# Four down-projection drains moved from ScalarE to VectorE, and the attention normalisation moved ahead of one product

## The edit

Drains of the down products of tiles 0 and 1 with group 2 or 3 (pairs 17 and 19) go from ScalarE to a new VectorE routine, which writes the same scaled values to `y_part`. VectorE does pair 17 ahead of its last p subtraction and pair 19 behind it. ScalarE does pair 16 after exponential step 6 and pair 18 after step 7, and has no others behind them. GpSimd's addition of these tiles waits for both engines. `normalise_o` now comes ahead of VectorE's fifth main item, directly behind `make_h`, instead of ahead of the sixth.

```diff
--- before.py
+++ after.py
@@ -115,9 +115,17 @@
 MAIN = 2
 
 
+def scaled_by_vector(item):
+
+    kind, tile, at = item
+    return kind == "y" and tile < 2 and at >= 2
+
+
 def drained_by_vector(item):
 
     kind, tile, at = item
+    if scaled_by_vector(item):
+        return True
     if kind == "y":
         return tile >= OT - 2 or (tile > POOL_Y and at < 2)
     return 0 < at < (HT - 1 if tile in POOL_ADDS else HT)
@@ -378,6 +386,9 @@
             def add_y(tile):
                 js = [j for j in range(HT) if not drained_by_vector(("y", tile, j))]
                 pool.wait_ge(*drained(("y", tile, js[-1])))
+                if scaled_by_vector(("y", tile, HT - 1)):
+                    js = range(HT)
+                    pool.wait_ge(*drained(("y", tile, HT - 1)))
                 if tile == 0:
                     pool.wait_ge(s["ysum_zeroed"], 1)
                 else:
@@ -438,7 +449,7 @@
                 if u == MAIN:
                     add_gate_up(FIRST_Y + 1)
                 for tile in (2 * u - 4, 2 * u - 3):
-                    if u > MAIN and not drained_by_vector(("y", tile, HT - 1)):
+                    if MAIN < u < PAIRS + 1:
                         add_y(tile)
 
             pool.wait_ge(s["residual_landed"], 16)
@@ -609,14 +620,11 @@
                 nc.scalar.activation(scores_of(kp), scores_of(kp), ACT.Exp, scale=exp_scale[:, 0:1]
                                      ).then_inc(s["exp_done"], 1)
                 if kp >= KP - 2:
-                    drain_early(EARLY + kp - (KP - 2))
+                    drain_early(EARLY + 2 * (kp - (KP - 2)))
                 if kp == 5:
                     act.wait_ge(s["wo_fit_ready"], 1)
                     nc.scalar.activation(wo16[:, 0, :], wo32[:], ACT.Copy, scale=fit[:, 3:4]
                                          ).then_inc(s["wo_hi_ready"], 1)
-
-            drain_early(AHEAD - 2)
-            drain_early(AHEAD - 1)
 
             def o_hi():
 
@@ -761,6 +769,20 @@
                     scale = (gate_dq if kind == "g" else up_dq)[:, tile, at:at + 1]
                 nc.vector.scalar_tensor_tensor(dst, ffn_out(item), scale, dst, ALU.mult, ALU.add
                                                ).then_inc(s["dve_drained"], 1)
+
+            def scale_y(item):
+
+                kind, tile, at = item
+                dve.wait_ge(*produced(item))
+                if tile in POOL_ADDS:
+                    dve.wait_ge(s["gu_added"], both_added(tile))
+                nc.vector.tensor_scalar(y_part[:, tile % Y_RING, at, :], ffn_out(item),
+                                        down_dq[:, at, tile:tile + 1], None, ALU.mult
+                                        ).then_inc(s["dve_drained"], 1)
+
+            def scale_early(pair):
+                for item in early(pair):
+                    scale_y(item)
 
             def make_h(u):
                 dve.wait_ge(s["silu_done"], u + 1)
@@ -894,6 +916,8 @@
                     accumulate_early(13 + kp)
                 if kp == KP - 3:
                     accumulate_early(EARLY - 1)
+                if kp == KP - 1:
+                    scale_early(EARLY + 1)
                 dve.wait_ge(s["p_hi_ready"], kp + 1)
                 dve.wait_ge(s["exp_done"], kp + 1)
                 nc.vector.tensor_tensor(p16[:, kp % P_RING, 1], scores_of(kp),
@@ -907,6 +931,8 @@
                 if kp == 6:
                     wo_lo()
 
+            scale_early(AHEAD - 1)
+
             def normalise_o():
                 sums = o_ps[:, 0:QT * (D + 1)].rearrange("p (q e) -> p q e", e=D + 1)
                 dve.wait_ge(s["pv_product"], KP)
@@ -940,10 +966,10 @@
 
             for u in range(MAIN, len(FFN_STEPS)):
                 for n, item in enumerate(i for i in FFN_STEPS[u] if drained_by_vector(i)):
-                    if u == MAIN and n == 5:
-                        normalise_o()
                     if n == (4 if u == MAIN else 3) and u < PAIRS:
                         make_h(u - 1)
+                    if u == MAIN and n == 4:
+                        normalise_o()
                     if u == MAIN + 1 and n == 0:
                         split_o()
                     if u == u_last and n == 9:
```

## What the kernel has to compute

```python
xn = _layernorm(x, axis=-1)                       # x: (1, 2048, 512)
qkv = einsum('bsc,cf->bsf', xn, Wqkv) + bqkv      # one head, d = 128
attn = softmax(einsum('bqd,bkd->bqk', q, k) / sqrt(d))
s = einsum('bqk,bkd->bqd', attn, v) @ Wo + bo
Wg, Wu, Wd = dequant(gate), dequant(up), dequant(down)   # int4, one scale per 128 inputs; inner 1792
h = silu(xn @ Wg.T) * (xn @ Wu.T)
g = silu(h @ Wd.T)
x = x + s * g
```

## The kernel as it stood

| | |
|---|---|
| median of 3 runs | 118.54 us (118.48 to 118.70) |
| profiled execution | 118.8 us, span 117.0 us on the slowest core (115.3 to 117.0) |
| busy: PE / DVE / ACT / POOL | 98.0 / 88.8 / 81.4 / 69.5 us |
| `y_part` drains on ScalarE (L529) | 42, mean 484 ns |
| granted TensorE clock, 60 to 110 us | 1.00 |

### One profiled run, no edit

The page is one execution under the profiler, slowest core; times in us unless marked ns, Lnnn a source line. Parts: engine busy times, 40 slices in busy tenths (PEclk is TensorE's granted clock), DMA queues, the critical chain, the costliest instruction groups (busy, mean ns, idle before and its releaser), DMA issues.

```text
span 117.0 us, 2750 instructions; the slowest of 8 cores (115.3 to 117.0 us)
## 1 busy us (share of the span) xinstructions
PE 98.0 (84%) x954; PEld 80.9 (69%) x954; DVE 88.8 (76%) x222; ACT 81.4 (70%) x168; POOL 69.5 (59%) x79
## 2 busy tenths in 40 slices
PE   6940799997899999999969999997999999986500
PEld 6940588896479589678838998885887777664300
DVE  0016999999798965859937786279889999899991
ACT  3001357687556567546999999998889898969740
POOL 7004559999919607117053000899199999999781
PEclk9999555899999999999999999999999999999995
DMA  1999999999999999999600000000000000000004
GB/s 32 195 242 271 296 364 192 223 208 223 187 169 157 159 181 176 187 153 157 131 15 0 6 0 0 0 0 8 0 0 0 0 8 0 0 0 0 8 20 160
DMA packets 6286, 12.07 MB, mean 103 GB/s; under 512 B 256, under 2 KB 2944, under 8 KB 6144
## 3 DMA queue, kind: packets, MB, share of 16 engines
q0 software_dynamic: 2224, 5.51, 30.2%
q1 hardware_dynamic: 3088, 5.24, 15.7%
q10 hardware_dynamic: 960, 1.14, 4.0%
HBM read 16.87 MB, written 0.52 MB: 149 GB/s over the span
## 4 chain that ended last, share of the span: by engine, by line
PE 40%; DVE 22%; ACT 13%; DMA 10%; issue 9%; POOL 2%; ACTq 1%; DVEq 0%; POOLq 0%
PE bank L1108 18%; DMA cols<-columns 10%; PE bank L1016 7%; DVE bn L696 5%; PE bank L1043 5%; ACT y_part L529 4%; PE bank L980 4%; DVE xnT L721 3%; DVE u L762 3%; PE bank L1180 2%; DVE ysum L762 2%; PE bank L1204 2%; DVE g L762 1%; ACT g L529 1%; ACT L544 1%
## 5 line engine op out<-in xcount | busy, mean ns | idle before, releaser
L385 POOL TENSOR_TENSOR ysum<-ysum,y_part 128x1024 f32<-128x1024 f32 (+1 forms) x12 | 25.0, 2084 | 12.0 <-ACT y_part L529 11.0
L1108 PE MATMUL bank<-xnT,gate_up 128*128 128x256 f16 x224 | 30.4, 272 | 2.0 <-ACT y_part L529 0.7
L1108 PEld LDWEIGHTS bank<-xnT,gate_up 128*128 128x128 f16 x224 | 20.8, 97 | 7.0 <-DVE u L762 2.2
L762 DVE SCALAR_TENSOR_TENSOR g<-bank,gate_dq,g 128x256 f32<-128x256 f32 x37 | 17.7, 479 | 9.1 <-PE bank L1108 7.1
L529 ACT ACTIVATE y_part<-bank,down_dq 128x256 f32<-128x256 f32 x42 | 17.2, 484 | 2.2 <-PE bank L1108 2.2
L1108 PE MATMUL bank<-h,down 128*128 128x256 f16 x112 | 16.0, 272 | 2.2 <-DVE ysum L762 0.7
L762 DVE SCALAR_TENSOR_TENSOR u<-bank,up_dq,u 128x256 f32<-128x256 f32 x37 | 17.6, 475 | 0.0
L696 DVE BATCH_NORM_STATS2 bn<-x_rows 128x6 f32<-128x512 f32 x16 | 10.0, 676 | 8.3 <-DMA x_rows<-x 8.3
L980 PE MATMUL bank<-ident,x_rows 128*128 128x128 f32 x64 | 10.4, 311 | 5.9 <-POOL x_rows L326 5.2
L1016 PE MATMUL bank<-xnT,wqkv 128*128 128x256 f16 (+1 forms) x72 | 13.5, 345 | 0.5 <-DVE xnT L721 0.5
L1108 PEld LDWEIGHTS bank<-h,down 128*128 128x128 f16 x112 | 10.3, 97 | 5.1 <-DVE ysum L762 1.7
(11 more groups left out here) (119 smaller groups left out, 184.2 us busy)
## 6 DMA issues: line engine op xcount, KB each, us to landing
x_rows<-x SPq DMA_DIRECT2D x3, 1024.0 KB, 20.5
gate_up<-gate_up_q POOLq DMA_DIRECT2D x1, 2560.0 KB, 33.0
down<-down_q POOLq DMA_DIRECT2D x1, 1792.0 KB, 35.0
x_rows<-x SPq DMA_DIRECT2D x2, 512.0 KB, 9.8
gate_up<-gate_up_q POOLq DMA_DIRECT2D x1, 1024.0 KB, 19.6
wqkv<-wqkv ACTq DMA_DIRECT2D x1, 768.0 KB, 10.3
x_res<-xT SPq DMA_DIRECT2D x1, 512.0 KB, 30.3
wo<-wo SPq DMA_DIRECT2D x1, 256.0 KB, 22.9
```

The source lines that it names most:

```text
L385: nc.gpsimd.tensor_tensor(ysum[:, js[0]:], ysum[:, js[0]:], y_part[:, tile % Y_RING, js[0]:], ALU.add).then_inc(s["y_added"], 1)
L762: nc.vector.scalar_tensor_tensor(dst, ffn_out(item), scale, dst, ALU.mult, ALU.add).then_inc(s["dve_drained"], 1)
L1108: last = nc.tensor.matmul(ffn_out(item), w, moving, start=(part == 0), stop=(part == 1))
```

## A guess before measuring

The prediction took ScalarE as the limit where the change acts, with only waits able to go on TensorE. It summed 118.54 - 0.7 = 117.84 and predicted 117.85 us, range 117.35 to 118.4.

## On the chip

Faster: a run takes 0.5% less time than it did.

The median is 117.87 us (117.76 to 118.13) after 118.54 us (118.32 to 118.70), five runs each; the ratio is 0.995, 95% interval 0.993 to 0.997. That is 0.67 us less.

The account below looks back on a forecast made before the run.

Parts of the forecast that it names:

- the one term of its sum, 0.7 us: The only saving subtracted from 118.54 us: h_lo before the next down product ends near 80.0 us instead of 80.69.
- TensorE's 0.39 us wait: TensorE's wait for a drain before the first gate/up product at 73.76 us; without it that product ends near 73.97.
- ScalarE restarts 0.72 us earlier: At the gate and up columns, ScalarE restarts near 73.97 us instead of 74.69, though 1.6 us of scalings leave it.
- h_lo comes 0.7 us earlier: Silu, ScalarE's copy of h and GpSimd's h_lo behind it, at 79.53 us, all come 0.7 us earlier.
- the two savings on TensorE: Waits of 0.39 us (drain) and 0.70 us (normalisation), together 1.1 us; the next down product needs h_lo, leaving 0.7 us.
- The 0.70 us wait: TensorE's wait for the normalisation before the transpose, to be removed by normalising right behind h, at 77.4 us or sooner.
- The gain passes to the end: From the down product to 88 us TensorE's work, then VectorE and TensorE in turn; no fixed event holds them back.
- The way to a slower kernel: VectorE, on the chain from 88 us, falls behind; TensorE waits for banks; time near 118.9 us; chance of slower 0.06.

## Review

### Why the prediction was right, and where it was not

The forecast was 117.85 us for a measured 117.87, down from 118.54. The time is right; the one term of its sum, 0.7 us, and the reason given for it are not.

**Main cause.** GpSimd starts its chain 0.46 us earlier (1.61 us after the last exponential step begins, for 2.07), while ScalarE, with four drains less, no longer holds h_lo. That chain is the two additions of the first down tiles, the additions of a gate and an up column, and then h_lo, the lower half of h that the next down product needs. It could not start before the last drain of tile 0. VectorE, with idle time ahead of its last p subtraction, now does that drain before ScalarE would have come to it, and from there the lead passes along GpSimd's rows, whose only gap is 0.17 us between the first two: h_lo starts 0.48 us earlier (7.82 for 8.30), the down product 0.48 us (9.12 for 9.60), and 0.48 us are still there at the fifth instruction of h_lo's kind (31.13 for 31.61). The same drain also freed a PSUM bank, which took away TensorE's 0.39 us wait. With tile 0's drains alone moved, h_lo came as early as with all four, within 0.02 us; with tile 1's alone moved, and the normalisation too, the time was 118.59 us against 118.61. That the chain held the path was tried by shortening it: with GpSimd's second addition halved, the kernel after fell to 117.55 us. The kernel before stayed at 118.62 with the same cut, as h_lo then waited 0.20 us for ScalarE's copy of h: before the change both engines held h_lo, and the gain needed both to come earlier, ScalarE by 0.80 us and GpSimd, which sets the size of the gain, by 0.48.

**The remaining 0.17 us** are not of the path that the change acts on. VectorE pauses about 0.16 us at record 315 of its instruction stream. Before, that fell among its last additions, where VectorE sets the end; the change makes the stream longer by eight records, and no pause shows among them. With eight idle memsets added to the kernel before, nothing else moved and the last stage started 0.17 us earlier (41.49 for 41.66). The prediction had no such term. 0.48 + 0.17 = 0.65 us, and the median moved by 0.67.

Step by step:

- *ScalarE restarts 0.72 us earlier, at TensorE's pace, not 1.6 us earlier.* Right: the gate column moved from 74.69 - 71.23 = 3.46 to 73.51 - 70.86 = 2.65 us behind the last exponential step, 0.81 us, and ScalarE then waited 0.66 us for TensorE. The copy of h ended 0.80 us earlier.
- *h_lo comes 0.7 us earlier, because it follows ScalarE's copy of h.* Wrong, and the step that failed. The copy came 0.80 us earlier, h_lo only 0.48. Before, GpSimd came free at 79.53 and the copy had ended at 79.45; the prediction took the copy for the only releaser and did not ask when GpSimd itself had been free. After, the copy was done 0.40 us before h_lo started, and GpSimd's own chain held it. h_lo's row before had no idle time ahead of it: its own queue was busy up to its start.
- *Of the two savings on TensorE, 0.39 + 0.70 us, only what h_lo allows is left.* Right in kind. The 0.70 us wait went and 0.99 us appeared at the next down product. With the normalisation back in its old place the time was 117.88 us: its move was worth nothing. What h_lo allowed was 0.48 us, and not 0.7.
- *The gain passes to the end.* Right. The lead of 0.64 us that the second h_lo had (13.11 for 13.75) fell back to 0.48 by the fifth (no run singles out what took it back), and from 90 us on the stages repeat each 6.00 us as before, led by TensorE and VectorE. Of TensorE's timeline after:

```profile
90.34 1.03 PE L1134 MATMUL bank<-xnT,gate_up 128*128 128x256 f16 x8 [0.23 <-DVE u L770]
...
96.34 1.03 PE L1134 MATMUL bank<-xnT,gate_up 128*128 128x256 f16 x8 [0.23 <-DVE u L770]
```

- *The way to a slower kernel, VectorE falling behind.* It did not come. VectorE's 1.2 us of extra work went into its idle time. From 90 us on TensorE's waits for VectorE stayed within 0.01 us of what they were, but for one new wait of 0.15 us that did not take from the lead.

That the total came out is luck: a term too large by 0.2 us (0.7 for 0.48) met a gain of 0.17 us that was not in the sum.

### What to carry to other kernels

Before an engine is named as what holds an instruction, look at when the instruction's own engine came free: a row without idle time ahead of it is held by its own queue as well, and relief elsewhere ends there. When several waits stand in a row ahead of one event, removing one moves it to the next. Work taken off a busy engine pays by the one release that gets earlier, so move first the instruction that another engine's gapless chain starts from. For tenths of a microsecond, align the traces at an instruction that stands just ahead of what you compare: here eight cores agreed within 0.06 us, while the times of one kernel spread over 0.4 us.

### What the runs showed of the hardware that was not expected

VectorE paused about 0.16 us at a fixed number of its own instruction stream, record 315 counting its wait instructions: seen at the same number with 336 and with 340 records in the stream, ahead of the fifth and of the third of its ten last additions, and with no visible cost with 344, where that record is a wait instruction.

The traces also record transfers of instructions. In all eight of them and on all eight cores, one of 8192 bytes starts 0.60 to 0.94 us behind the start of VectorE's record 315, wherever that record falls (counted from the last exponential step, at 39.8 us for 39.14 before and at 37.5 for 36.84 after). Another one starts 0.16 to 0.95 us behind record 187, 128 records earlier, and in the two kernels in which tile 0's or tile 1's drains alone were moved, VectorE's drain at record 187 is late by about 0.15 us as well; in the kernel after it is not. So the pause stands near a transfer of instructions each time, and fetching is the likely reason, but not a shown one: the transfer starts behind the pause, so VectorE was not waiting for that transfer, and what it does in the pause stays open. The Trainium skill ("Runtime: NRT & Kernel Launch", Instruction fetch mechanics) says that engines refill their instruction memory in blocks of 256 instructions and that crossing a block's end is mostly hidden. Here the two transfers were of 8192 bytes and came 128 records apart, and the pause near one of them cost 0.17 us where VectorE had no idle time.

The chain of waits of the kernel before put that pause down to TensorE's last product, which ended 39.14 us after the last exponential step began, just ahead of the addition at 39.17. With eight idle memsets more on VectorE the product still ended at 39.10, and the same addition started at 39.00, ahead of it: it did not wait for this product.
